# A lookup-and-interaction tower on one core: GpSimd's folds behind a begun stage of lookups, two constants on another queue

**Profiler page.** One profiled execution on the slowest core, in us unless ns is written; L12 is line 12 of the kernel. 1 busy time (PEld: TensorE's weight loads), 2 busy tenths in 40 slices (PEclk: granted clock), 3 DMA queues, 4 the chain that ended last, 5 costly groups with the idle time before them and its releaser, 6 DMA issues.

```text
span 211.7 us, 4232 instructions
## 1 busy us (share of the span) xinstructions
PE 204.4 (97%) x1240; PEld 87.8 (41%) x1240; DVE 159.5 (75%) x162; ACT 146.7 (69%) x1060; POOL 119.5 (56%) x127
## 2 busy tenths in 40 slices
PE   7999996999999999998899999999999999999994
PEld 2455542344554353444353444544335333333441
DVE  0878447698989898998798997999999999801000
ACT  2346311249999999999979999999999993001313
POOL 3778777777777777778787777682133233100000
PEclk9999999999999999999999999999999999999999
DMA  4766995137458769999999988998799999910000
GB/s 155 169 183 173 367 324 197 31 81 217 131 139 266 276 158 238 242 227 252 235 234 204 266 190 191 213 206 164 146 196 190 203 186 196 195 31 0 0 0 0
DMA packets 14798, 37.43 MB, mean 177 GB/s; under 512 B 4156, under 2 KB 4416, under 8 KB 14008
## 3 DMA queue, kind: packets, MB, share of 16 engines
q0 software_dynamic: 6960, 19.93, 48.2%
q1 hardware_dynamic: 6460, 15.56, 22.7%
q10 hardware_dynamic: 1356, 1.67, 2.6%
HBM read 16.18 MB, written 0.00 MB: 76 GB/s over the span
## 4 chain that ended last, share of the span: by engine, by line
PE 84%; DMA 6%; issue 4%; POOL 2%; DVE 2%; ACT 0%; DVEq 0%
PE u_ps L918 29%; PE z_ps L950 12%; PE u_ps L902 11%; PE u_ps L627 7%; DMA prod<-prod 6%; PE u_ps L873 5%; PE u_ps L913 4%; PE t_ps L849 3%; PE t_ps L882 3%; PE u_ps L865 3%; PE u_ps L963 2%; POOL gathered L712 2%; DVE prod L838 2%; PE z_ps L873 2%; PE u_ps L908 2%
## 5 line engine op out<-in xcount | busy, mean ns | idle before, releaser
L768 ACT ACTIVATE early<-early 128x64 f32<-128x64 f32 x512 | 122.4, 243 | 2.9 <-DVE early L838 2.9
L768 ACT ACTIVATION_READ_ACCUMULATOR early<-early 128x1 f32 x512 | 97.0, 189 | 0.0
L919 PE MATMUL u_ps<-factor,k_sb 64*128 64x512 f32 x160 | 78.1, 610 | 0.0
L838 DVE TENSOR_TENSOR prod<-u_ps,split 128x1024 f32<-128x1024 f32 x64 | 74.2, 1215 | 4.9 <-PE u_ps L919 4.9
L918 PE MATMUL u_ps<-factor,k_sb 64*128 64x512 f32 x160 | 77.8, 608 | 0.0
L712 POOL DMA_INDIRECT gathered<-in_tbl,ids_sb x64 | 62.0, 969 | 19.5 <-issue 19.5
L918 PEld LDWEIGHTS u_ps<-factor,k_sb 64*128 64x128 f32 x160 | 27.0, 185 | 40.4 <-issue 39.8
L723 POOL DMA_DIRECT2D prod<-prod x27 | 24.9, 921 | 29.8 <-DVE prod L838 29.3
L712 POOL DMA_INDIRECT quads<-in_tbl,ids_sb x32 | 32.7, 1022 | 12.1 <-issue 9.4
L838 DVE TENSOR_TENSOR early<-u_ps,quads 128x1024 f32<-128x1024 f32 x32 | 37.6, 1215 | 1.0 <-PE u_ps L902 0.9
L838 DVE TENSOR_TENSOR prod<-u_ps,factor 128x1024 f32<-128x1024 f32 x28 | 32.6, 1217 | 5.9 <-PE u_ps L919 5.3
(11 more groups left out here) (54 smaller groups left out, 135.5 us busy)
## 6 DMA issues: line engine op xcount, KB each, us to landing
prod<-prod POOLq DMA_DIRECT2D x22, 512.0 KB, 6.1
k_sb<-in_kern SPq DMA_DIRECT2D x9, 768.0 KB, 6.5
prod<-prod POOLq DMA_DIRECT2D x5, 1024.0 KB, 10.6
split<-factor SPq DMA_DIRECT2D x48, 64.0 KB
prod<-in_tbl ACTq DMA_DIRECT2D x6, 224.0 KB
early<-in_hot_ids SPq DMA_DIRECT2D x4, 256.0 KB, 4.5
swapped<-factor SPq DMA_DIRECT2D x8, 128.0 KB, 10.1
gathered<-in_tbl,ids_sb POOLq DMA_INDIRECT x64, 4.1
```

The costliest lines, as they stand in the source:

```text
L768: last = act.activation(one, one, ACT.Copy, accum_out=batch_z[:, 2 * (w % 2) + t, z:z + 1])
L838: dve.tensor_tensor(to, u_ps[n % NU][:, :, :], by, ALU.mult).then_inc(prod_ready, 1)
L919: last = pe.matmul(u[:, 1, :], k[E:P, :], factor[E:P, J, :], start=True, stop=True)
```

**Timings so far.**

| | us |
|---|---|
| time, median of 3 runs (lowest, highest) | 213.84 (212.54, 214.64) |
| profiled execution: time / span | 213.48 / 211.7 |
| TensorE busy | 204.4 (97%) |
| VectorE busy | 159.5 (75%) |
| ScalarE busy | 146.7 (69%) |
| GpSimd busy | 119.5 (56%) |
| VectorE busy, 20 us from 80 to 100 | 18.50 |
| VectorE busy, 20 us from 140 to 160 | 19.98 |

**Reference program.**

```python
e = jnp.stack([tbl_f[ids[:, f]] for f in range(32)], axis=1)       # 512 x 32 x 64, float32
row_idx, col_idx = np.triu_indices(32, k=1)                        # 496 pairs
z = jnp.einsum('bpe,fpe,bpf->bp', e[:, row_idx, :], kernel, e[:, col_idx, :])
h = jnp.concatenate([z, dense_ctx], axis=1)                        # 512 x 512
h = jnp.maximum(h @ W_top1 + b_top1, 0.0)
h = jnp.maximum(h @ W_top2 + b_top2, 0.0)
y = h @ W_top3
```

**Modification.** In `plan()`, a fold isn't placed while the next lookup is in the middle of its stage, if that stage is 11 or lower and the simulation is far enough for that lookup. SP issues the transfers of `ident` and `sel_sb`, ahead of the kernel's chunks, and ScalarE no longer does. Chunk 3 still goes with the first ones; chunks 4, 5 and 6 wait for blocks 4, 12 and 18, where they had waited for 0, 4 and 12, and SP's other copies are placed by the same numbers.

```diff
-EARLY_CHUNKS = 4
+EARLY_CHUNKS = 3
...
+FOLDS_BETWEEN = 11
...
     def pool_until(until):
         while True:
             begin = max(pool, folds[0][1]) if folds else NEVER
+            if lookups and lookups[0][1] and lookups[0][0] <= FOLDS_BETWEEN and next_lookup() < until:
+                begin = NEVER
             if begin <= next_lookup() and begin < until:
                 fold()
...
+            def chunk_after(c):
+
+                return edges[c - 3] if c < 6 else 18 if c == 6 else edges[c - CHUNKS_AHEAD]
...
             wait_front(sp, len(HOT_STAGES))
+            sp.dma_start(ident[:, :], ident_d).then_inc(const_in, 16)
+            sp.dma_start(sel_sb[:, :], sel).then_inc(const_in, 16)
             for c in range(EARLY_CHUNKS):
                 load_chunk(c)
...
             for c in range(EARLY_CHUNKS, chunks + CHUNKS_AHEAD):
-                while moves and moves[0][0] < edges[c - CHUNKS_AHEAD]:
+                while moves and moves[0][0] < chunk_after(c):
...
                 if c < chunks:
-                    sp.wait_ge(u_ready, edges[c - CHUNKS_AHEAD])
+                    sp.wait_ge(u_ready, chunk_after(c))
                     load_chunk(c)
...
-            act.dma_start(ident[:, :], ident_d).then_inc(const_in, 16)
-            act.dma_start(sel_sb[:, :], sel).then_inc(const_in, 16)
             low_out(len(HOT_STAGES) - 1)
```

**Forecast.** It took VectorE, nearly without a pause from 140 us to its last product, to carry early gains to the end, with GpSimd's pace limiting the lead. Sum: 213.84 - 1.5 (constants) - 0.5 (stage 11) = 211.8 us, range 209.8 to 214.2.

**Effect.** The edit cost 2.8% of the run time.

The changed kernel took 219.26 us (median of 4, 218.91 to 220.47), the kernel before, beside it, 213.92 us: a ratio of 1.0279, with a 95% interval of 1.0218 to 1.0339. It is slower.

A forecast was written before the change was run, and what follows sets the result against it.

The forecast's parts named there:

- -1.5 us for the constants: TensorE's stop at 32.40 us before its first turn: `ident` sent ahead of the chunks removes it, gaining about 1.3 to 1.7 us.
- -0.5 us for stage 11: TensorE and VectorE lose 0.7 to 0.9 us around stage 11's turn; 0.5 us of it counted as won.
- strongest way to the other side: Delayed stage 11 fold lands late, TensorE's sums and VectorE's slots wait some 4 us: 216.3 us; slower by over 1%: 0.11.
- The step on the delayed fold: The fold at 82.34 us goes some 4 us later, next to one whose transfer takes 12.64 us; no cost in the sum.
- The stop of 1.68 us: TensorE at 32.40 us, ahead of its first turn, taken to wait for `ident`; should go once `ident` precedes the chunks.
- What it wins early should reach the end: VectorE, nearly without a pause from 140 us to its last product, should keep the early gain: about 1.3 to 1.7 us.
- that bound: Turns of stages 6 to 9: about 1.8 us of lead fits before GpSimd's pace holds it; lookups land in 4.1 us.
- Stage 11's lookups: The fold at 82.34 us stands before the stage's last four lookups; with it moved, those would end about 2 us sooner.

**Why the prediction was wrong.**

**The main cause.** The rule that holds a fold (an accumulating DMA of GpSimd) back moved, through the simulation in `plan()`, two sums and a turn of TensorE (matmuls against the constants `sel_sb` and `ident`) ahead of blocks 72 to 75 of 124, and the fold that the first of these sums needs had not landed. This order alone, in the kernel before with all folds, constants and chunks where they were, took 218.83 us against 213.46 us, a ratio of 1.026 (1.0208 to 1.0313), where the whole change has 1.0279. TensorE stopped there for 2.41 us, its granted clock fell to 0.50, and VectorE, busy 19.98 of 20 us in the stretch from 140 us on before, idled for 6.40 us. Block 72 needed nothing of that fold, but stood behind its sum: in the kernel before, where all up to block 71 is the same, it began at 120.79 us, right behind block 71. The fallen clock is the smaller part: one of the four executions kept a mean granted clock of 1.0 and took 217.77 us.

The Trainium skill says on the page "PSUM — Partial Sum Buffer", section "Engine vs sequencer instructions", that matmuls "start and complete in program order". The trace agrees: in that kernel no matmul was between the end of block 71 at 120.75 us and the sum at 123.16 us.

**The step that failed: the sum had no term for TensorE's order.** The prediction counted -1.5 us for the constants and -0.5 us for stage 11, and had nothing for TensorE's sums and turns to move. Its strongest way to the other side, a stop of some 4 us for a late fold and 216.3 us in all, had the mechanism for one place and not the other. With TensorE and ScalarE in the old order and all else as in the changed kernel, the time was 215.14 us (1.0044).

Why did the order move, and why did that cost so much? `plan()` gives the issue of a fold's last part 1.25 us and counts on a two-part fold being there 6.5 us behind it (its constants `FOLD_US` and `FOLDED_US`), 7.75 us in all. In the trace of before the issue of that part began at 110.57 us, and it landed 12.6 us later, at 123.2 us. In the old order the sum came at 125.16 us, behind four more blocks, and waited for nothing. Little tipped it: the simulation has this fold ready at 118.35 us in both, and TensorE done with block 71 at 118.15 us in the kernel before, ahead of it, and at 118.89 us in the changed one, behind it.

**The step on the delayed fold.** The prediction saw that the fold would go some 4 us later, next to another, and counted nothing for it; the way to the other side had the delayed fold itself come late. In the changed kernel the delayed fold's own sum waited only 0.43 us, and the one that came late was the next. With TensorE's order of before put back from block 72 on in the changed kernel, so that the late landing was left, the ratio was still 1.0133 (1.0019 to 1.0246), some 2.8 us of 213.46; one execution at a mean granted clock of 1.0 took 214.59 us. With the old order in all places the same late landing became two stops of 2.02 and 1.51 us at a full clock, and the ratio was 1.0044, so how much it costs depends on the order and the clock as well. In the changed kernel the next fold was issued 1.6 us sooner than before (86.88 instead of 88.45 us) and yet landed 1.7 us later (102.8 instead of 101.1 us). The windows suggest why. First the kernel before, then the changed one; the DMA share is the second number from the right, the granted clock the third:

```profile
84.00:86.00 2.00, 2.00 (x14) 1.10 (x12) 2.00 (x2) 2.00 (x18) 1.65 (x2) 1.00 1.07 266
86.00:88.00 2.00, 2.00 (x16) 1.09 (x12) 2.00 (x3) 2.00 (x19) 1.45 (x2) 1.00 1.05 229
```

```profile
84.00:86.00 2.00, 2.00 (x18) 1.49 (x16) 2.00 (x2) 2.00 (x18) 1.60 (x2) 1.00 0.71 206
86.00:88.00 2.00, 2.00 (x16) 0.49 (x12) 2.00 (x3) 2.00 (x18) 2.00 (x3) 1.00 0.37 76
...
104.00:106.00 2.00, 2.00 (x6) 0.80 (x6) 0.46 (x1) 2.00 (x19) 1.49 (x2) 0.56 1.05 230
106.00:108.00 2.00, 2.00 (x8) 0.89 (x6) 1.52 (x2) 2.00 (x19) 0.00 (x0) 0.59 1.03 207
```

Before, the DMA share was 0.88 or more in every window from 78 to 122 us. Holding one fold back left them part idle from 84 to 88 us: (1.07 - 0.71 + 1.05 - 0.37) x 2 us is 2.1 us of their time, and what followed landed about so much later. With that fold alone put back, the next one's sum began at 100.81 us instead of 102.81, so the delay is the cause; the account by idle shares is an estimate. With the rule for the folds alone it gives 1.2 us (0.90, 0.97 and 0.74 from 84 to 90 us against 1.07, 1.05 and 1.07), and there the sum began 1.8 us late in an execution that was 0.75 us late already.

The Trainium skill says on the page "DMA: Bandwidth & Descriptors", section "Issuing engines are not separate DMA queues", that transfers of all issuing engines end up on the same 16 DMA engines and interleave. The trace agrees as far as it goes: from 78 to 122 us before, the queue with GpSimd's lookups and folds took 80% of the 16 engines' time and that with SP's transfers 22%.

TensorE then stopped for 3.77 us in the changed kernel, against 0.70 us before, and its granted clock was 0.56 and 0.59 from 104 to 108 us, a mixture of its two levels, 2.4 and 1.2 GHz, mostly the lower: block 57's matmuls began 0.86 us apart instead of 0.43. The sum before and after the change, with the wait ahead of it:

```profile
101.14 1.07 PE L950 MATMUL z_ps<-prod,sel_sb 128*32 128x512 f32 x8 [0.70 <-DMA prod<-prod]
```

```profile
102.81 1.06 PE L959 MATMUL z_ps<-prod,sel_sb 128*32 128x512 f32 x8 [3.77 <-DMA prod<-prod]
```

**Why the two losses don't add up.** Alone they are 1.3% and 2.6%, together 2.8%. With both, TensorE reaches the moved sum late by the first loss, and waits 0.97 us there instead of 2.41 us; block 72's product starts at 128.37 us with both and at 128.42 us with the order alone. What sets it in both is the landing of that fold, with two sums and a turn behind it. That the two starts are the same is luck: with both, the fold's sum began 1.6 us later (124.75 instead of 123.16 us), and with the order alone the sums and the turn took as much longer, at the fallen clock.

**The constants: right in the mechanism, wrong in what reaches the end.** The stop of 1.68 us was the wait for `ident` and `sel_sb` (TensorE waits for both there): with the transfers moved alone it was gone, and VectorE's ninth product came 2.02 us early, 0.31 us of which the first product had too. "What it wins early should reach the end" failed: that kernel took 213.67 us against 214.22 us (0.9989, 0.9957 to 1.0021). A turn waited 1.46 us for lookups that GpSimd issues at its own pace. The prediction had that bound, but let 1.8 us of lead through, with lookups that land in 4.1 us; this stage's last lookup, issued at 44.45 us, was there at 50.81 us, 6.4 us later, and 0.5 us of the lead was left. The rest went at a sum that waited 1.56 us for a fold in the full DMA engines.

**Stage 11's lookups: right in what moved, wrong in the 0.5 us.** They ended 2.15 us sooner (86.29 instead of 88.44 us), and the wait of 0.68 us for ScalarE behind stage 11's turn is gone. But it went with the turn, which the new order has two blocks sooner: with the lookups about as early (86.53 us) and TensorE in the old order it was 0.7 us as before. It saved nothing, as the sum behind it waited longer.

**What to carry to other kernels.**

Where a simulation orders the engines, a change to one queue changes them all: compare the orders step by step before you price anything, and look at each sum or turn that moved ahead for the measured landing of what it needs. TensorE did its steps in the order of its queue here, so a step that is placed early and waits holds up all the ready work behind it; a fixed landing time in the simulation (7.75 us from the start of the issue here, 12.6 us measured between full DMA engines) makes such steps. And a transfer held back while the DMA engines are full can make the next one late (2.0 us here), and time won ahead of data that come no sooner ends as a longer wait.

**What the runs showed of the hardware.**

TensorE's clock made a stop dearer than its length. After the stop of 2.41 us in the kernel with the new order alone, the granted clock was 0.50 (the 1.2 GHz level) from 124 to 126 us, and the two sums took 3.23 us instead of 1.92 and the turn 0.99 us instead of 0.66. The length of the stop didn't tell: in the kernel with the rule for the folds alone, 2.37 us at 102.91 us left the clock at 1.00, and 2.13 us at 125.49 us was followed by 0.50. Two stops of 2.02 and 1.51 us, in the kernel with TensorE in the old order, left it at 1.00. It also spread the times of one kernel: with the late landing alone, 214.59 us at a mean clock of 1.0 and 217.30 us at 0.984. Of 23 executions of the kernel before that ran beside the experiments, four had a mean clock of 0.990 or 0.991 and took 215.73 to 216.99 us, the others, at 0.998 or more, 212.67 to 215.03 us.
